# The order of the five score groups in the first attention of a four-layer kernel

## The chip, the cores and the metric

The kernel runs on one core of one Trainium2 chip. The metric is the device time of one execution in microseconds, the median of several runs. Besides it, one execution was taken by the hardware profiler; all rows of the trace come from that one.

## What is computed

Four layers, each with a residual: a first attention, an expert layer, a second attention, and the expert layer again. Only the first attention is touched by the change. Cut to that, the reference is:

```python
x = x + _L0_attn_a_ref(_layernorm(x), Wq, Wk, Wq2, Wk2, Wv, Wproj)   # x: (32, 256, 128), float32

def _L0_attn_a_ref(x, Wq, Wk, Wq2, Wk2, Wv, Wproj):                  # 16 heads of 8
    q, k, q2, k2, v = (proj(W) for W in (Wq, Wk, Wq2, Wk2, Wv))
    q, k, q2, k2 = rotary of each
    scores = einsum('bqhd,bkhd->bhqk', q, k)
    scores2 = einsum('bqhd,bkhd->bhqk', q2, k2)
    pattern = scores / 8 * (scores2 / 8)
    pattern = where(causal, pattern, 0.0)
    z = einsum('bhqk,bkhd->bhqd', pattern, v)
    y = z.transpose(0, 2, 1, 3).reshape(B, T, 128)
    return y @ Wproj.T
```

There is no softmax: the two score matrices are multiplied element by element, masked, and multiplied with the values.

## The kernel before

The kernel is a sequence of phases with a barrier between them: first attention, normalising for the experts, experts, loading rows and folding weights, second attention, and normalising and experts again. Every engine's program is written out by hand, and the engines meet through semaphores alone. Each engine runs its own instructions in the order in which its program lists them.

The first attention (`attention_a`) walks over the 32 batch elements. Element g is one *turn*: each of the five blocks (SyncE, GpSimd = POOL, ScalarE = ACT, VectorE = DVE, TensorE = PE) has its own function `turn`, whose order of steps is the schedule. `more` is the number of turns still to come, at most 3; steps that prepare later turns are left out at the end.

The causal scores of one element are cut into five *groups*, listed in `GROUPS`, and the number n of a group is its place in that list:

- "wide" (twice, one for each half of the heads): the first 128 keys against the last 128 queries. All of it is seen, so no mask is applied.
- "edge" (twice): keys 0 to 127 against queries 64 to 127, and keys 128 to 255 against queries 128 to 191. A mask is applied.
- "own" (the leftover): the first 64 keys against the first 64 queries, and the last 64 against the last 64, for both halves of the heads. A mask is applied, and the product with the values uses `own_v`, in which the values of the other 64 keys of each tile are zero.

Each group goes through the same steps, each on two buffers b = 0 and 1:

1. PE `scores(g, par, n)` (L654): first and second scores into PSUM. Waits until the first scores of the group before are copied, and, for the second scores, for an earlier product of DVE.
2. ACT `copy_first` (L432): the first scores to SBUF.
3. DVE `product` (L544): first times second scores into `patt`, which has three buffers (`LAG`).
4. POOL `mask` (L359), for edge and own only: `patt` times the causal mask, in place.
5. PE `z` (L682): `patt` times the values, added up in PSUM over the five groups. A wide group waits for DVE's product, an edge or own group for POOL's mask, and the own group for `own_v` as well.

PE's turn lists, in this order: scores 0, z 3 of the turn before, projection of the next element (second part), scores 1, z 4 of the turn before, values of the next element, scores 2, turning of the next element's queries and keys (`turn_side`, L643, which waits for POOL's `add`), z 0, scores 3, z 1, turning of x (`turn_xn`), scores 4, z 2, output projection of the turn before, projection of the element after next (first part).

POOL's turn lists: the second `add` of the rotated rows of the next element, mask of position 1, `own_values` of the next element (two multiplications that write `own_v`), masks of positions 3 and 4, the first `add` of the element after next. DVE's turn lists: product 0, residual add of an earlier element, rotation of the next element's second half, product 1, statistics of an earlier element, product 2, product 3, product 4, rotation of the first half. In turns 1 to 5 DVE also measures the rest of x, between products 2 and 3.

SP only issues the loads of x, weights and constants ahead of the loop. The last matmul that adds into z carries `stop`; in the list of before that is the last one of "own".

Of the kernel before, what the change touches and what calls it, by code (L numbers as in the profile page):

```python
# [22 lines left out]
P = 128  # L23
# [170 lines left out]
def attention_a(nc, sem, d, k):  # L194
# [4 lines left out]
    HALVES = QUADS // 2  # L199
    KINDS = 2  # L200
    Q = P // 2
    GROUPS = [("wide", 0), ("edge", 0), ("wide", 1), ("edge", 1), ("own", None)]
    STEPS = len(GROUPS)
    LAG = 3
    MASKED = [n for n, (form, half) in enumerate(GROUPS) if form != "wide"]
    MASKS = len(MASKED)
# [8 lines left out]
    with ExitStack() as ctx:  # L215
        def sb(name, shape, dt=F32):
            return ctx.enter_context(nc.sbuf_tensor(f"{name}_aa", shape, dt))
# [11 lines left out]
        own = sb("own", [P, 4])  # L229
# [7 lines left out]
        v = [sb(f"v{i}", [P, PER, QUADS * (4 * 32 + DH)]) for i in range(2)]  # L237
# [4 lines left out]
        own_v = [sb(f"own_v{i}", [P, PER, QUADS * (4 * 32 + DH)]) for i in range(2)]  # L242
# [43 lines left out]
        def plan(turn):  # L286
            for g in range(B):
                turn(g, g % 2, min(3, B - 1 - g))

        def group(g, n):  # L290
            return STEPS * g + n
# [4 lines left out]
        with nc.Block() as block:  # L296
# [48 lines left out]
            @block.gpsimd  # L345
            def _(pool):
                pool.memset(blank[:], 0.0).then_inc(blank_done, 1)
                for t in (*v, *own_v):
                    pool.memset(t[:], 0.0).then_inc(cleared, 1)
                pool.wait_ge(weights, 16 * 9)  # L350

                def add(g, t):
                    pool.wait_ge(terms_done, 3 * (PER * g + t + 1))
                    if g > 0:
                        pool.wait_ge(turned, 2 * g)
                    pool.tensor_tensor(roped[:, t, :, :, :].rearrange("p s h e -> p (s h e)"), straight[:, t, :, :].rearrange("p s e -> p (s e)"),  # L356
                                       crossed[:, t, :, :].rearrange("p s e -> p (s e)"), ALU.add).then_inc(roped_done, 1)

                def mask(g, n):  # L359
                    for b in range(2):  # L360
                        unit = patt[group(g, n) % LAG][:, b, :]
                        pool.wait_ge(patt_done, 2 * group(g, n) + b + 1)
                        if GROUPS[n][0] == "edge":
                            unit = unit.rearrange("p (s h q) -> p s h q", s=2, h=4)
                            seen = causal[:, 0:2, None, :].broadcast_to([P, 2, 4, Q])
                        else:
                            unit = unit.rearrange("p (h q) -> p h q", h=8)
                            seen = causal[:, 2, None, :].broadcast_to([P, 8, Q])
                        pool.tensor_tensor(unit, unit, seen, ALU.mult).then_inc(masked, 1)  # L369

                def own_values(g, par):
                    pool.wait_ge(v_copied, PER * g + PER)
                    for t in range(PER):
                        used, kept = (of[par][:, t, :].rearrange("p (q r) -> p q r", q=QUADS)[:, :, 0:4 * 32].rearrange(
                            "p q (c w) -> p q c w", c=4)[:, :, :, 0:DH] for of in (v, own_v))
                        pool.tensor_scalar(kept, used, sides[:, t:t + 1], None, ALU.mult).then_inc(own_v_done, 1)

                add(0, 0)
                add(0, 1)
                pool.wait_ge(cleared, 4)  # L380
                pool.wait_ge(own_done, 2)
                own_values(0, 0)
                add(1, 0)

                def turn(g, par, more):
                    if more:
                        add(g + 1, 1)
                    mask(g, 1)
                    if more:
                        own_values(g + 1, 1 - par)  # L390
                    mask(g, 3)
                    mask(g, 4)
                    if more >= 2:
                        add(g + 2, 0)

                plan(turn)
# [214 lines left out]
            def _(pe):  # L611
# [42 lines left out]
                def scores(g, par, n):  # L654
                    form, half = GROUPS[n]
                    keys, queries = k_t[par], q_t[par]
                    unit = 2 * group(g, n)
                    if n == 0:
                        pe.wait_ge(q_spread, 4 * g + 4)
                        pe.wait_ge(k_copied, g + 1)  # L660
                    if unit:
                        pe.wait_ge(first_copied, unit)
                    if form == "wide":
                        parts = [(slice(0, P), half, slice(0, P), slice(P, T), slice(0, 4 * P))]
                    elif form == "edge":
                        parts = [(slice(0, P), half, slice(0, P), slice(Q, P), slice(0, 4 * Q)),
                                 (slice(0, P), half, slice(P, T), slice(P, P + Q), slice(4 * Q, 8 * Q))]
                    else:
                        parts = [(out, h, cols, cols, slice(4 * Q * h, 4 * Q * h + 4 * Q)) for h in range(HALVES)
                                 for out, cols in ((slice(0, Q), slice(0, Q)), (slice(Q, P), slice(P + Q, T)))]  # L670
                    for i, (out, h, key_cols, query_cols, place) in enumerate(parts):
                        for kind in range(KINDS):
                            for b in range(2):
                                rows = slice(32 * (2 * b + kind), 32 * (2 * b + kind) + 32)
                                if i == 0 and kind and unit + b > 2:
                                    pe.wait_ge(patt_done, unit + b - 2)
                                room = p_second[(unit + b) % ROOMS] if kind else p_first[b]
                                mm = pe.matmul(room[out, place], keys[rows, h, key_cols], queries[rows, h, :, query_cols], start=True, stop=True)  # L678
                                if i == len(parts) - 1:
                                    mm.then_inc(second_done if kind else first_done, 1)  # L680

                def z(g, par, n):  # L682
                    form, half = GROUPS[n]
                    unit = patt[group(g, n) % LAG]
                    if form == "wide":
                        pe.wait_ge(patt_done, 2 * group(g, n) + 2)
                    else:
                        pe.wait_ge(masked, 2 * (MASKS * g + MASKED.index(n) + 1))
                    if form == "own":
                        pe.wait_ge(own_v_done, PER * g + PER)  # L690
                    if n == 0:
                        pe.wait_ge(v_copied, PER * g + PER)
                        if g > 0:
                            pe.wait_ge(z_copied, g)
                        else:
                            pe.wait_ge(blank_done, 1)
                        for c in range(4):
                            pe.matmul(p_z[32 * c:32 * c + 32, 0:T], blank[:, 0:32], blank[:], start=True, stop=False)
                    for b in range(2):
                        if form == "wide":  # L700
                            parts = [(v[par], 0, half, slice(P, T), 0, False)]
                        elif form == "edge":
                            parts = [(v[par], 0, half, slice(Q, P), 0, False), (v[par], 1, half, slice(P, P + Q), 4 * Q, False)]
                        else:
                            parts = [(own_v[par], t, h, cols, 4 * Q * h, t == 1 and h == 1 and b == 1) for h in range(HALVES)
                                     for t, cols in ((0, slice(0, Q)), (1, slice(P + Q, T)))]
                        for of_v, t, of, cols, place, ends in parts:
                            wide = cols.stop - cols.start
                            for c in range(4):
                                h = 4 * (2 * of + b) + c  # L710
                                mm = pe.matmul(p_z[32 * c:32 * c + 32, cols], of_v[:, t, 32 * h:32 * h + 32],  # L711
                                               unit[:, b, place + c * wide:place + (c + 1) * wide], start=False, stop=ends)
                    mm.then_inc(z_done, 1)
# [1369 lines left out]
```

## Time and profile before

| | us |
|---|---|
| median of the runs | 1306.7 |
| lowest of the runs | 1305.11 |
| the profiled execution | 1306.26 |
| its span, first to last instruction | 1304.5 |

The page gives, for each engine, the busy time and its share of the span; a timeline gives single groups of instructions with start, busy time, engine, line, operation, what is written and read, and in brackets the idle time of the engine just before and what ended it. Instructions on PE overlap, so the distance between the starts of two steps tells more than their busy times. Line numbers are those of the kernel as printed above.

### The profile page before, as it was taken

The page shows a single profiled execution, that of the slowest core. Times are in us where ns is not written, and L with a number is a line of the kernel's source. Part 1 is how long each engine was busy: PE and PEld are TensorE (multiplying, and loading weights), DVE is VectorE, ACT ScalarE, POOL GpSimd, SP SyncE. Part 2 cuts the span into 40 slices and gives each one's busy share as a digit, 9 for nine tenths or more (in the row PEclk, how much of TensorE's full clock was granted, in tenths as well). Part 3 has the DMA queues.
Part 4 walks back from the last instruction along what each step waited for, and adds up shares of the span by engine and source line. Part 5 has one row for each costly group of instructions (what it writes and reads, how often), then busy time and mean ns, then how long its engine had stood idle before and what let it go on. Part 6 is the DMA issues. An engine that isn't in the chain of part 4 may idle for free. (4 is left out here: it accounts for less than half of the span.)

```text
span 1304.5 us, 36665 instructions
## 1 busy us (share of the span) xinstructions
PE 1049.0 (80%) x14370; PEld 725.1 (56%) x14370; DVE 843.9 (65%) x2732; ACT 666.3 (51%) x1390; POOL 741.4 (57%) x683
## 2 busy tenths in 40 slices
PE   4999999999999954479999932939995448899992
PEld 1555556556565532157767731828883215676772
DVE  4787677676767667888884005856666788888400
ACT  3777777777777637122333403847665712223340
POOL 2887888888888710137778860004440013777786
PEclk9999999999999976579999965959997657999997
DMA  7000000000000025113343335000003510334333
GB/s 182 20 4 3 3 3 4 4 3 3 3 3 4 3 80 170 53 27 54 61 70 61 63 31 130 0 0 1 2 2 86 172 48 26 56 65 67 62 61 31
DMA packets 84614, 56.01 MB, mean 43 GB/s; under 512 B 13472, under 2 KB 76448, under 8 KB 84448
## 3 DMA queue, kind: packets, MB, share of 16 engines
q1 hardware_dynamic: 61920, 36.92, 10.2%
q0 software_dynamic: 22528, 16.79, 9.7%
q8 instruction: 114, 1.87, 0.6%
q14 instruction: 52, 0.43, 0.1%
HBM read 28.53 MB, written 25.17 MB: 41 GB/s over the span
## 5 line engine op out<-in xcount | busy, mean ns | idle before, releaser
L552 DVE TENSOR_TENSOR patt_aa<-p_second_aa,first_aa 128x512 f32<-128x512 f32 x320 | 205.6, 684 | 115.8 <-ACT first_aa L438 73.2
L1456 POOL DMA_INDIRECT rows_e<-norm_rows,index_e x128 | 127.9, 999 | 240.0 <-DVE index_e L1172 202.2
L369 POOL TENSOR_TENSOR patt_aa<-patt_aa,causal_aa 128x512 f32<-128x512 f32 x192 | 240.5, 1277 | 36.3 <-DVE patt_aa L552 36.3
L438 ACT ACTIVATE first_aa<-p_first_aa 128x512 f32<-128x512 f32 x320 | 173.7, 595 | 115.1 <-PE p_first_aa L678 115.0
L678 PE MATMUL p_first_aa<-q_t_aa,k_t_aa 32*128 32x256 f32 (+2 forms) x1280 | 189.6, 445 | 8.3 <-ACT first_aa L438 8.3
L678 PE MATMUL p_second_aa<-q_t_aa,k_t_aa 32*128 32x256 f32 (+2 forms) x1280 | 195.7, 444 | 0.0
L1294 PE MATMUL p_h_e<-rows_t_e,w_e 128*128 128x512 f32 x256 | 137.7, 654 | 0.2
L1304 PE MATMUL p_y_e<-w_e,hid_e 128*128 128x128 f32 x1024 | 135.2, 275 | 0.0
L1372 PE MATMUL p_cnt_e<-reach_e,ones_e 128*128 128x240 bf16 x448 | 83.9, 319 | 63.6 <-DVE reach_e L1218 63.6
L678 PEld LDWEIGHTS p_first_aa<-q_t_aa,k_t_aa 32*128 32x128 f32 (+1 forms) x1280 | 85.1, 162 | 84.0 <-ACT first_aa L438 42.3
L1423 ACT ACTIVATE hid_e<-p_h_e,b_e 128x512 f32<-128x512 f32 x128 | 87.9, 687 | 81.0 <-PE p_h_e L1294 81.0
L1304 PEld LDWEIGHTS p_y_e<-w_e,hid_e 128*128 128x128 f32 x1024 | 124.6, 192 | 0.0
L356 POOL TENSOR_TENSOR roped_aa<-straight_aa,crossed_aa 128x512 f32<-128x512 f32 x64 | 81.7, 1276 | 64.7 <-DVE crossed_aa L541 62.6
L1465 POOL DMA_INDIRECT ffn_rows<-yb_e,index_e x64 | 102.2, 1597 | 26.9 <-issue 19.8
L1465 POOL DMA_INDIRECT out<-yb_e,index_e x64 | 101.9, 1592 | 27.0 <-issue 19.9
L1413 ACT ACTIVATE rows_t_e<-p_t_e,bias,gain 128x512 f32<-128x512 f32 x32 | 25.1, 783 | 157.1 <-PE p_t_e L1285 157.1
L1372 PEld LDWEIGHTS p_cnt_e<-reach_e,ones_e 128*128 128x128 bf16 x448 | 39.2, 107 | 104.8 <-DVE reach_e L1218 81.8
L678 PEld LDWEIGHTS p_second_aa<-q_t_aa,k_t_aa 32*128 32x128 f32 (+1 forms) x1280 | 91.6, 163 | 6.0 <-DVE patt_aa L552 3.0
L1294 PEld LDWEIGHTS p_h_e<-rows_t_e,w_e 128*128 128x128 f32 x256 | 70.8, 315 | 30.9 <-issue 25.9
L711 PEld LDWEIGHTS p_z_aa<-patt_aa,v_aa 128*32 128x32 f32 x3072 | 57.8, 109 | 47.2 <-issue 24.4
L711 PE MATMUL p_z_aa<-patt_aa,v_aa 128*32 128x64 f32 (+1 forms) x3072 | 82.0, 240 | 0.5 <-POOL patt_aa L369 0.5
L425 ACT ACTIVATE q_t_aa<-p_turn_aa,own_aa 128x512 f32<-128x512 f32 x128 | 80.8, 690 | 0.5 <-PE p_turn_aa L651 0.5
(267 smaller groups left out, 2124.7 us busy)
## 6 DMA issues: line engine op xcount, KB each, us to landing
norm_rows<-norm_n SPq DMA_DIRECT2D x32, 256.0 KB, 2.4
w_e<-L_ffn_w SPq DMA_DIRECT2D x32, 256.0 KB, 2.9
ffn_rows<-x SPq DMA_DIRECT2D x8, 512.0 KB, 3.2
x<-ffn_rows SPq DMA_DIRECT2D x8, 512.0 KB, 7.4
out<-x SPq DMA_DIRECT2D x8, 512.0 KB, 3.2
rows_e<-norm_rows,index_e POOLq DMA_INDIRECT x128
b_e<-L_ffn_b SPq DMA_DIRECT2D x16, 64.0 KB, 3.8
ffn_rows<-yb_e,index_e POOLq DMA_INDIRECT x64
```

The lines of the kernel that those rows point to most:

```text
L356: pool.tensor_tensor(roped[:, t, :, :, :].rearrange("p s h e -> p (s h e)"), straight[:, t, :, :].rearrange("p s e -> p (s e)"), crossed[: ...
L369: pool.tensor_tensor(unit, unit, seen, ALU.mult).then_inc(masked, 1)
L438: act.activation(first[group(g, n) % 2][:, b, :], p_first[b][:], ACT.Identity).then_inc(first_copied, 1)
L552: dve.tensor_tensor(patt[of % LAG][:, b, :], p_second[unit % ROOMS][:], first[of % 2][:, b, :], ALU.mult).then_inc(patt_done, 1)
L678: mm = pe.matmul(room[out, place], keys[rows, h, key_cols], queries[rows, h, :, query_cols], start=True, stop=True)
L711: mm = pe.matmul(p_z[32 * c:32 * c + 32, cols], of_v[:, t, 32 * h:32 * h + 32], unit[:, b, place + c * wide:place + (c + 1) * wide], start ...
L1294: pe.matmul(p_h[m % 2][:], w1[par][:, f:F:FC], rows_t[:, h * 512:(h + 1) * 512], start=True, stop=True).then_inc(up_done, 1)
L1304: mm = pe.matmul(p_y[t // 4][:, (t % 4) * D:(t % 4 + 1) * D], hid[:, f, t * P:(t + 1) * P], w2[par][:, f, :], start=False, stop=(f == FC - 1))
L1372: mm = pe.matmul(p_cnt[:, 0:SPAN * CANDS], ones[:], reach[:, q // 2, :, (q % 2) * SPAN:(q % 2 + 1) * SPAN], start=(q == 0), stop=(q == TIL ...
L1423: act.activation(hid[:, f, h * 512:(h + 1) * 512], p_h[m % 2][:], ACT.Gelu_apprx_tanh, bias=b1[par][:, f:f + 1]).then_inc(gelu_done, 1)
L1456: pool.indirect_dma_start(rows[lpar][:, j, :], None, norm_rows, bass.IndirectOffsetOnAxis(ap=list_of(l, lpar)[:, j:j + 1], axis=0)).then_i ...
L1465: pool.indirect_dma_start(ffn_rows, bass.IndirectOffsetOnAxis(ap=list_of(c, par)[:, j:j + 1], axis=0), yb[par][:, j, :], None, compute_op= ...
```

## The change

The order of the list `GROUPS` becomes wide, own, edge, wide, edge. The steps of every turn name their groups by position, so all five engines follow. POOL's second mask in a turn is now that of position 2 in place of 3. The `stop` flag moves to the last matmul of the last edge group, as that is now the last to add into z.

```diff
-    GROUPS = [("wide", 0), ("edge", 0), ("wide", 1), ("edge", 1), ("own", None)]
+    GROUPS = [("wide", 0), ("own", None), ("edge", 0), ("wide", 1), ("edge", 1)]
     STEPS = len(GROUPS)
     LAG = 3
     MASKED = [n for n, (form, half) in enumerate(GROUPS) if form != "wide"]
...
                     mask(g, 1)
                     if more:
                         own_values(g + 1, 1 - par)
-                    mask(g, 3)
+                    mask(g, 2)
                     mask(g, 4)
                     if more >= 2:
                         add(g + 2, 0)
...
                         elif form == "edge":
-                            parts = [(v[par], 0, half, slice(Q, P), 0, False), (v[par], 1, half, slice(P, P + Q), 4 * Q, False)]
+                            parts = [(v[par], 0, half, slice(Q, P), 0, False), (v[par], 1, half, slice(P, P + Q), 4 * Q, half == 1 and b == 1)]
                         else:
-                            parts = [(own_v[par], t, h, cols, 4 * Q * h, t == 1 and h == 1 and b == 1) for h in range(HALVES)
+                            parts = [(own_v[par], t, h, cols, 4 * Q * h, False) for h in range(HALVES)
                                      for t, cols in ((0, slice(0, Q)), (1, slice(P + Q, T)))]
```

## Rows read from the trace of the kernel before

**Rows 1.** The page, part 1: busy us, share of the span, instructions.

```profile
PE 1049.0 (80%) x14370; PEld 725.1 (56%) x14370; DVE 843.9 (65%) x2732; ACT 666.3 (51%) x1390; POOL 741.4 (57%) x683
```

**Rows 2.** Windows: stretch, its length, busy us of each engine, granted clock, DMA.

```profile
core 0: us, PE busy (x) PEld busy (x) DVE busy (x) ACT busy (x) POOL busy (x), PEclk, DMA share, GB/s
...
110.00:436.00 326.00, 321.14 (x7264) 191.12 (x7256) 234.24 (x461) 241.85 (x505) 268.92 (x242) 1.00 0.01 3
...
440.00:458.00 18.00, 16.11 (x387) 10.52 (x384) 11.08 (x21) 11.78 (x24) 12.70 (x12) 1.00 0.01 3
...
462.70:466.00 3.30, 2.76 (x80) 2.29 (x80) 0.00 (x0) 0.38 (x1) 0.00 (x0) 0.50 0.00 0
```

**Rows 3.** Waits from 110 to 436 us: us in total, times, longest.

```profile
PEld p_z_aa L711 <- POOL patt_aa L369: 18.2, 24, 0.8
...
PE p_first_aa L678 <- ACT first_aa L438: 4.9, 24, 0.2
```

**Rows 4.** PE timeline of one turn: S0, Z3, Z4, values, turning, Z1, xn, S4, Z2, output, S0.

```profile
205.92 0.70 PE L678 MATMUL p_first_aa<-q_t_aa,k_t_aa 32*128 32x512 f32 x2
...
206.99 0.65 PE L711 MATMUL p_z_aa<-patt_aa,v_aa 128*32 128x64 f32 x32
...
209.63 1.10 PE L711 MATMUL p_z_aa<-patt_aa,own_v_aa 128*32 128x64 f32 x64
210.54 0.62 PE L639 MATMUL p_misc_aa<-w_v_aa,xn_t_aa 128*32 128x128 f32 x16
...
212.29 0.66 PE L651 MATMUL p_turn_aa<-ident,roped_aa 128*128 128x128 f32 x4
...
215.05 0.65 PE L711 MATMUL p_z_aa<-patt_aa,v_aa 128*32 128x64 f32 x32
215.63 0.44 PE L619 MATMUL p_misc_aa<-ident,xn_aa 128*128 128x128 f32 x2
216.27 0.43 PE L678 MATMUL p_first_aa<-q_t_aa,k_t_aa 32*64 32x256 f32 x2 [0.20 <-ACT first_aa L438]
...
217.54 0.64 PE L711 MATMUL p_z_aa<-patt_aa,v_aa 128*32 128x128 f32 x16
218.00 0.62 PE L723 MATMUL p_misc_aa<-w_proj_aa,z_t_aa 128*32 128x128 f32 x16
...
219.41 0.70 PE L678 MATMUL p_first_aa<-q_t_aa,k_t_aa 32*128 32x512 f32 x2
```

**Rows 5.** PE timeline: the first scores of turns 0, 7 and 30.

```profile
27.40 1.22 PE L678 MATMUL p_first_aa<-q_t_aa,k_t_aa 32*128 32x512 f32 x2
...
124.96 0.70 PE L678 MATMUL p_first_aa<-q_t_aa,k_t_aa 32*128 32x512 f32 x2
...
435.30 0.70 PE L678 MATMUL p_first_aa<-q_t_aa,k_t_aa 32*128 32x512 f32 x2
```

**Rows 6.** POOL timeline of the same turn: add, mask 1, own values, masks 3 and 4.

```profile
210.66 1.28 POOL L356 TENSOR_TENSOR roped_aa<-straight_aa,crossed_aa 128x512 f32<-128x512 f32 x1 [1.38 <-DVE crossed_aa L541]
211.90 2.51 POOL L369 TENSOR_TENSOR patt_aa<-patt_aa,causal_aa 128x512 f32<-128x512 f32 x2
214.37 1.20 POOL L376 TENSOR_SCALAR own_v_aa<-v_aa,sides_aa 128x128 f32<-128x128 f32 x2
216.54 5.01 POOL L369 TENSOR_TENSOR patt_aa<-patt_aa,causal_aa 128x512 f32<-128x512 f32 x4 [0.97 <-DVE patt_aa L552]
```

**Rows 7.** DVE timeline of the same turn: product 0, rotation, product 1.

```profile
207.71 1.29 DVE L552 TENSOR_TENSOR patt_aa<-p_second_aa,first_aa 128x512 f32<-128x512 f32 x2 [0.30 <-ACT first_aa L438]
...
209.24 0.68 DVE L537 TENSOR_TENSOR straight_aa<-p_turn_aa,rope_aa 128x512 f32<-128x512 f32 x1
...
210.50 1.27 DVE L552 TENSOR_TENSOR patt_aa<-p_second_aa,first_aa 128x512 f32<-128x512 f32 x2
```

**Rows 8.** POOL's and PE's timelines at the end of the stage: last masks, last products.

```profile
457.69 4.99 POOL L369 TENSOR_TENSOR patt_aa<-patt_aa,causal_aa 128x512 f32<-128x512 f32 x4 [2.13 <-DVE patt_aa L552]
...
460.26 0.65 PE L711 MATMUL p_z_aa<-patt_aa,v_aa 128*32 128x64 f32 x32 [0.47 <-POOL patt_aa L369]
462.74 1.94 PE L711 MATMUL p_z_aa<-patt_aa,own_v_aa 128*32 128x64 f32 x64 [1.83 <-POOL patt_aa L369]
```

## The prediction

> **What bounds the kernel now.** I read the page first, then the windows by stage, then the waits of the stage that the change touches, then each engine's timeline of one turn there. The page names TensorE (PE) as the busiest engine, 80% of a 1304.5 us span [rows 1], but that is a mean over eight phases. The change touches one of them, the first attention, which loops over 32 batch elements ("turns") in roughly the first 465 us. In that stage PE is busy 321.14 of 326 us at the full granted clock, while POOL is busy 268.92 and VectorE (DVE) 234.24 [rows 2]. The stage is PE's. The waits say the same more sharply: in 24 turns PE's matmuls wait 4.9 us in all, 0.2 a turn, for ScalarE's (ACT) copy of a first-score group; the other PE entry, 18.2 us for a mask, is on the weight loads (PEld), which run ahead, and the matmul behind them starts as soon as its turn comes [rows 3].
>
> So the turn has to be read as a sequence in PE's order. I take the turn that starts at 205.92; the next starts at 219.41, 13.49 us later [rows 4], and so do the others: 23 turns from 124.96 to 435.30 make 310.34/23 = 13.49 [rows 5]. I write S0 to S4 for the five score groups, Z0 to Z4 for the products of the masked pattern with the values, each by its position in the list; Z3 and Z4 of a turn run early in the next one. Times from here on count from the start of S0. Before, POOL masks positions 1, 3 and 4: mask 1 at 5.98, then the own values for the next turn at 8.45, then masks 3 and 4 back to back from 10.62, over at 15.63 [rows 6]. Those last two are not wanted until Z3 and Z4 in the next turn. That is why a POOL busy four fifths of the time holds nobody up.
>
> **What the change moves.** The work is the same: as many matmuls, copies, products and masks. No DMA and no queue on SP is touched; the loads of x and of the constants are issued as before. What moves is which group is at which place. The leftover group ("own") goes from position 4 to 1, edges from 1 and 3 to 2 and 4, the second wide from 2 to 3. So POOL's masks now belong to positions 1, 2 and 4, and Z2, which was a wide product that waited for DVE alone, is now an edge product that waits for POOL's second mask. The wait is old in kind but new in place, and on PE it stands ahead of the output projection of the turn before, of the next projection P0, and of the next S0.
>
> *When is mask 2 ready?* POOL's order is: add (rotated rows, second half), mask 1, own values, mask 2. The add starts at 210.66, which is 4.74 in the turn, behind a DVE chain that the change leaves alone: product of S0 at 1.79, the rotation from 3.32, the product of S1 at 4.58 [rows 6, 7]. From there, by start-to-start times: add 1.24 (to 211.90), mask pair 2.47 (to 214.37), own values 1.20 less an overlap of 0.03 with what follows, as between add and mask, so 1.17, and a further mask pair 2.51 [rows 6]. Sum: 4.74 + 1.24 + 2.47 + 1.17 + 2.51 = 12.13. The product of S2 is no limit: S0's began 0.72 after its scores ended (1.07 to 1.79) and took 1.29 [rows 4, 7], so S2's, whose scores end at 6.37, should be over by about 8.4, an estimate, long before POOL is free at 9.62. PE starts 0.07 us behind a mask's end (half of 4.99 from 457.69 is over at 460.19, PE starts at 460.26) or 0.06 (all of it over at 462.68, PE at 462.74) [rows 8]; I take 0.07. So Z2 can start at 12.20.
>
> *When would PE come to Z2?* S2 still ends at 6.37, where the turning of queries and keys begins [rows 4]: its last quarter waits for the first product of S1, which DVE reaches at 4.58 whatever PE does [rows 7]. So a shorter Z3 or Z4 in the first half buys nothing. From 6.37 to Z1 it was 2.76, and with a wide group in place of an edge it stays so, since both stream the same columns (four matmuls of 512, or eight of 256); Z1 at 9.13. Z1 is now the leftover: 0.91 (209.63 to 210.54) against 0.58 for an edge (215.05 to 215.63). The turning of x takes 0.44, so S4 starts at 10.48, where the copy of S3 is already there: the 0.20 that S4 waited before goes away. S4 takes between the 1.07 of a group without a wait (205.92 to 206.99) and the 1.27 that the last group took with one in its midst (216.27 to 217.54) [rows 4]. PE comes to Z2 at 11.6 to 11.8, and stands there 0.4 to 0.6 us. This is the step on which the sign hangs: everything that PE gains or loses between S2 and Z2 is swallowed by this wait.
>
> *The new turn.* Z2 at 12.20, an edge product 0.58, then output projection and P0 as before, 218.00 to 219.41, 1.41 [rows 4]: the next S0 at 14.19 against 13.49, +0.70. Bounds: the edge product up to 0.65 (busy time of its row), the own values 1.13 to 1.20, the release 0.06 or 0.07: +0.65 to +0.80. I take 0.70. For 23 equal turns that is +16.1 us (15.0 to 18.4).
>
> *The other turns.* Turns 0 to 6 took 124.96 - 27.40 = 97.56, 13.94 each [rows 5], since DVE also measures the rest of x there. If the new ones are 14.19 as well, the wait at Z2 covers that extra work and each costs 0.25; if the extra stays on top, 0.70. Turn 30 lacks parts of a turn and is put with them: eight turns at the midpoint 0.47, +3.8 us (2.0 to 5.6).
>
> *The tail.* Before, the last product is the leftover's, behind the last mask, at 462.74; it takes 1.94 us where it takes 1.10 in mid-loop [rows 4, 8], as PE had idled 1.83 and the granted clock of that stretch is 0.50, the 1.2 GHz level [rows 2]. Now the last is an edge product, 0.65 in the row at 460.26; the last mask ends about where it did. This gives back 0 to 1.3 us; I take 1.0, nearer to the rows' difference.
>
> Sum: 16.1 + 3.8 - 1.0 = +18.9 us on the profiled execution's 1306.26, that is 1325. The median of the runs shown, 1306.7, lies 0.4 above that execution, so the forecast is 1.4% over it.
>
> *Does the clock hold?* The new wait leaves PE idle about 0.6 us of 14.2 per turn. Between 440 and 458 PE is already idle 1.89 of 18 us, and the granted clock of that stretch is 1.00, 2.4 GHz [rows 2]. The Trainium skill ("TensorE: Matmul & The Clock Gate", section "A second HAM failure mode: psum-queue depth-cycling") speaks against this change: it tells of a kernel whose short PE idles between groups of matmuls made the clock swing between its levels. By that rule the stage would lose far more than the wait itself (rival C has the price); by the row it loses nothing, and I go by the row.
>
> **Rivals.** *A, forecast:* mask 2 ends last before Z2: 1325, own range 1322 to 1330 (all lower bounds, all upper bounds).
>
> *B, not slower: mask 2 is ready when PE comes.* Then PE alone sets the turn: Z2 at 11.6 + 0.58 + 1.41 = 13.6, +0.1 a turn, and with the tail's gain 1308 to 1309. It decides if POOL ends 0.6 us sooner than 12.13, for instance if the DVE chain to the add were that much shorter. Were the first half to shorten as well by what Z3 and Z4 lose there (0.12 from 0.58 to 0.46, and 0.33 from 0.91 to 0.58), the turn would be near 13.15 and the time near 1295: faster, but by less than 2%. Speaking for it: POOL's idle of 0.97 ahead of mask 3 [rows 6] becomes usable. Against: own values already stand directly behind mask 1, and that chain of 4.74 + 7.39 us contains no idle time of POOL.
>
> *C, the clock falls in the loop.* PE's work in a turn is about 13.3 us; the leftover product took 1.94 in place of 1.10 at the lower level [rows 4, 8]. Each tenth of the turn's matmuls at the lower level costs at most 1.3 us a turn, some 40 us over 31 turns: 1345 and more. Against it stands the stretch from 440 to 458.
>
> *D, the wait is longer than I work out.* It passes 2% when each turn costs another 0.25 us, a wait at Z2 of about 0.9, for instance if masks run slower beside other DVE operations than they do now: 1333 to 1338. Against: pairs take 2.47 to 2.51 start to start and in busy time alike, beside products and without [rows 6, 8].
>
> **How the numbers follow.** A 0.79, B 0.10, C 0.03, D 0.08. The predicted time is A's. A range that leaves out no more than 2 in 10 is A widened by the bounds and the lower part of D: 1316 to 1334. About 2% is what a measurement of this kernel can tell from no change; that line lies at 1306.7 x 1.02 = 1332.8, just above A. Faster by over 2%, below 1280.6: none of the cases reaches it, 0.01 for what I do not see. Slower by over 2%: C, D and a little of A's upper edge, 0.12. Within: 0.87.
>
> **What would show it.** In the changed profile: a PE wait for POOL's mask ahead of the product at the end of each turn, 0.4 to 0.6 us; turns of 14.1 to 14.3 in mid-loop; PE's 0.2 us wait for ACT ahead of S4 gone; POOL's order add, mask, own values, mask without idle time between; S2 still ending near 6.4; the granted clock at 1.00 through the stage; the later phases as long as before. The forecast is wrong if turns are 13.6 or less (mask 2 is early, B), if matmuls double in time (C), or if the chain to POOL's add moves away from 4.74.

## The result and the profile after

The changed kernel takes 1323.53 us (median), the kernel before 1306.32: a ratio of 1.0133, 95% interval 1.012 to 1.0146. One of the four runs of the kernel before took 2558.77 us, and the ratio is taken without it. The forecast was 1325, no change by 2%, range 1316 to 1334. The profiled execution took 1322.68 us with a span of 1320.9, against 1306.26 and 1304.5: 16.4 us more in both.

The page of the kernel after, part 1 (busy us, share of the span, instructions):

```profile
PE 1049.3 (79%) x14370; PEld 721.5 (55%) x14370; DVE 848.0 (64%) x2732; ACT 660.6 (50%) x1390; POOL 739.9 (56%) x683
```

The windows view of the kernel after, over the same stretch as in [rows 2] (length, busy us of PE, PEld, DVE, ACT and POOL, granted clock, DMA share and GB/s):

```profile
110.00:436.00 326.00, 311.20 (x7004) 182.99 (x7008) 224.53 (x442) 228.48 (x487) 255.61 (x230) 1.00 0.01 3
```

The waits of the kernel after in that stretch (us in total, times, longest), those of PE's matmuls at Z2 and ahead of the first scores:

```profile
PE p_z_aa L711 <- POOL patt_aa L369: 10.3, 23, 0.5
...
PE p_first_aa L678 <- ACT first_aa L438: 3.8, 22, 0.2
```

The page's busy times and counts are those of [rows 1]: the work is the same. In 326 us PE got through 7004 matmuls where it did 7264, at the same clock. Less was done because PE now waits: 10.3 us in 23 turns, 0.45 a turn, for a POOL mask. In [rows 3] no PE entry names POOL. That entry is the new wait at Z2.

One turn of the kernel after in PE's timeline: S0, an edge product in the first half and the values behind it, turning, Z1, turning of x, S4, Z2, output, P0, next S0 (start us, busy us, and in brackets the idle time ahead and what ended it):

```profile
212.22 0.70 PE L678 MATMUL p_first_aa<-q_t_aa,k_t_aa 32*128 32x512 f32 x2
...
215.90 0.65 PE L711 MATMUL p_z_aa<-patt_aa,v_aa 128*32 128x64 f32 x32
216.37 0.62 PE L639 MATMUL p_misc_aa<-w_v_aa,xn_t_aa 128*32 128x128 f32 x16
...
218.60 0.66 PE L651 MATMUL p_turn_aa<-ident,roped_aa 128*128 128x128 f32 x4
...
221.35 1.10 PE L711 MATMUL p_z_aa<-patt_aa,own_v_aa 128*32 128x64 f32 x64
222.38 0.44 PE L619 MATMUL p_misc_aa<-ident,xn_aa 128*128 128x128 f32 x2
222.75 0.48 PE L678 MATMUL p_first_aa<-q_t_aa,k_t_aa 32*128 32x256 f32 x2
...
224.38 0.65 PE L711 MATMUL p_z_aa<-patt_aa,v_aa 128*32 128x64 f32 x32 [0.44 <-POOL patt_aa L369]
224.85 0.62 PE L723 MATMUL p_misc_aa<-w_proj_aa,z_t_aa 128*32 128x128 f32 x16
225.29 1.04 PE L629 MATMUL p_turn_aa<-w_qk_aa,xn_t_aa 128*32 128x512 f32 x8
226.26 0.70 PE L678 MATMUL p_first_aa<-q_t_aa,k_t_aa 32*128 32x512 f32 x2
```

POOL's timeline of the kernel after in the same turn: add, mask 1, own values, mask 2.

```profile
216.97 1.26 POOL L356 TENSOR_TENSOR roped_aa<-straight_aa,crossed_aa 128x512 f32<-128x512 f32 x1 [1.59 <-DVE crossed_aa L541]
218.20 2.50 POOL L369 TENSOR_TENSOR patt_aa<-patt_aa,causal_aa 128x512 f32<-128x512 f32 x2
220.69 1.17 POOL L376 TENSOR_SCALAR own_v_aa<-v_aa,sides_aa 128x128 f32<-128x128 f32 x2
221.83 2.49 POOL L369 TENSOR_TENSOR patt_aa<-patt_aa,causal_aa 128x512 f32<-128x512 f32 x2
```

The four POOL steps have no idle time between them, and the last is over at 224.32, 12.10 after S0. PE is free at 224.38 - 0.44 = 223.94, which is 11.72, and starts 0.06 behind the mask. The turn is 14.05 long against 13.49 [rows 4]. S4's wait for ACT is gone, as forecast (222.75 carries no mark). The 0.17 a turn that is left in the waits for ACT's copy now sits ahead of S2, in the half that DVE paces, where it costs nothing: the turning starts at 6.38 as it did at 6.37.

**Where the 16.4 us lie.** PE's timeline of the kernel after, S0 of turns 0, 7 and 30 (before: [rows 5]):

```profile
26.55 1.22 PE L678 MATMUL p_first_aa<-q_t_aa,k_t_aa 32*128 32x512 f32 x2
...
127.92 0.70 PE L678 MATMUL p_first_aa<-q_t_aa,k_t_aa 32*128 32x512 f32 x2
...
451.05 0.70 PE L678 MATMUL p_first_aa<-q_t_aa,k_t_aa 32*128 32x512 f32 x2
```

DVE's timeline of the kernel after, its first instruction of the next phase, which I take as the end of the stage:

```profile
482.61 0.06 DVE L163 MEMSET eps_n<- 128x1 f32 x1 [1.04 <-PEq L80]
```

The same row of the kernel before:

```profile
468.26 0.06 DVE L163 MEMSET eps_n<- 128x1 f32 x1 [1.04 <-PEq L80]
```

| stretch | before | after | difference | forecast |
|---|---|---|---|---|
| up to S0 of turn 0 | 27.40 | 26.55 | -0.85 | 0 |
| turns 0 to 6 | 97.56 | 101.37 | +3.81 | +3.3 (7 x 0.47) |
| turns 7 to 29 | 310.34 | 323.13 | +12.79 | +16.1 |
| turn 30 to the end of the stage | 32.96 | 31.56 | -1.40 | -0.5 (+0.5 - 1.0) |
| all that follows | 836.2 | 838.3 | +2.1 | 0 |

The last line is code that the change doesn't touch. Over the ten profiled kernels of this study that remainder (span less the end of the stage) lies between 836.2 and 838.3, without order: the run that lengthens the stage most has 838.2, the next one 836.4, the kernel before 836.2. I read it as the spread of single executions, as I do the first line (the start varies by about 1 us in the same way), and judge the experiments by their turns as well as by their times.

### The profile page after: what moved, and what is told of

Its sections match the earlier page's. It is cut to its first block and busy times, and to the rows that moved or that the text cites. A ratio compares the mean times of both kernels' runs of the same rounds, so it can differ in the third digit from the quotient of the medians.

```text
span 1320.9 us, 36665 instructions
## 1 busy us (share of the span) xinstructions
PE 1049.3 (79%) x14370; PEld 721.5 (55%) x14370; DVE 848.0 (64%) x2732; ACT 660.6 (50%) x1390; POOL 739.9 (56%) x683
## 5 line engine op out<-in xcount | busy, mean ns | idle before, releaser
L678 PE MATMUL p_first_aa<-q_t_aa,k_t_aa 32*128 32x256 f32 (+2 forms) x1280 | 181.9, 444 | 7.4 <-ACT first_aa L438 7.2
L678 PEld LDWEIGHTS p_first_aa<-q_t_aa,k_t_aa 32*128 32x128 f32 (+1 forms) x1280 | 79.8, 162 | 83.2 <-ACT first_aa L438 47.6
L678 PEld LDWEIGHTS p_second_aa<-q_t_aa,k_t_aa 32*128 32x128 f32 (+1 forms) x1280 | 94.3, 163 | 7.1 <-DVE patt_aa L552 3.9
```

## The experiments

All edits are made to the changed kernel. Every one of them computes the whole output. Where a kernel adds instructions, they do work twice or write to a spare buffer. A new buffer or semaphore shifts line numbers by one to three. The kernel before, run beside them, had a median of 1306.6.

**1. Is it the wait, or PE's order?** Rival to the wait: the turn is longer because the leftover product now stands in the second half, which PE paces. In the first run POOL makes mask 2 ahead of the own values, so that it is early by some 1.2 us, and PE's order stays that of the change:

```diff
                     mask(g, 1)
+                    mask(g, 2)
                     if more:
                         own_values(g + 1, 1 - par)
-                    mask(g, 2)
```

> The changed kernel, but on POOL the mask of position 2 stands ahead of the own values of the next turn. Mask theory: mask 2 ends at about 10.95 in the turn in place of 12.1, before PE comes to its product at 11.7; the turn is 13.6 us, 1308 us in all (1306 to 1311). Order theory: 1322 to 1325.

Measured: 1310.06 us, ratio 1.0027 (1.0017 to 1.0037). POOL's timeline of one turn of this kernel, whose S0 starts at 208.11:

```profile
214.08 4.98 POOL L369 TENSOR_TENSOR patt_aa<-patt_aa,causal_aa 128x512 f32<-128x512 f32 x4
219.03 1.19 POOL L376 TENSOR_SCALAR own_v_aa<-v_aa,sides_aa 128x128 f32<-128x128 f32 x2
```

PE's timeline of the same turn, Z2 and the next S0:

```profile
219.84 0.65 PE L711 MATMUL p_z_aa<-patt_aa,v_aa 128*32 128x64 f32 x32
...
221.72 0.70 PE L678 MATMUL p_first_aa<-q_t_aa,k_t_aa 32*128 32x512 f32 x2
```

Masks 1 and 2 are one group of four, over at 219.06. Z2 comes at 219.84 with no mark of a wait, and the turn is 221.72 - 208.11 = 13.61. So of the change's 0.56 a turn, 14.05 - 13.61 = 0.44 is the wait and 13.61 - 13.49 = 0.12 is PE's own order. The own values, done 1.2 later, hold nobody up: they are wanted in the next turn.

The second run leaves POOL alone and moves Z2 on PE behind the output projection and P0, two steps that need no mask:

```diff
                     scores(g, par, 4)
-                    z(g, par, 2)
                     if g > 0:
                         output(g - 1)
                     if more >= 2:
                         projection(g + 2, 0)
+                    z(g, par, 2)
```

> The changed kernel, but on TensorE the product of position 2 stands behind the output projection and the next projection. Mask theory (the wait for POOL's second mask, in front of that work, sets the turn): PE reaches the product about 13.1 us into the turn, after the mask ended at 12.1, so the wait is gone and PE's own work sets the turn: 13.6 us in place of 14.05, 1308 us in all (1306 to 1311). Order theory (the leftover product in the second half of the turn makes PE's sequence longer, and the wait only shows it): the work is all still there, 1322 to 1325.

Measured: 1315.93 us, ratio 1.0067 (1.0051 to 1.0084), and a turn of 13.76: slower than expected, by a second wait that stood behind the first. PE's timeline, output, P0 and Z2:

```profile
223.62 0.65 PE L723 MATMUL p_misc_aa<-w_proj_aa,z_t_aa 128*32 128x128 f32 x16
224.29 1.06 PE L629 MATMUL p_turn_aa<-w_qk_aa,xn_t_aa 128*32 128x512 f32 x8
225.15 0.66 PE L711 MATMUL p_z_aa<-patt_aa,v_aa 128*32 128x64 f32 x32
```

and ACT's spread of the turned queries, which empties the PSUM tile that P0 writes:

```profile
222.89 1.26 ACT L425 ACTIVATE q_t_aa<-p_turn_aa,own_aa 128x512 f32<-128x512 f32 x2
```

Z2 waits for nothing now, but P0 comes 0.67 behind the output projection where it was 0.44: the spread ends at 224.15, and P0 may not start before it (L625). What the wait at Z2 had covered is late next. The rest of the miss is in turns 5 and 6, below.

**2. How the time follows the wait.** Two runs make mask 2 later: the own values are written twice, once for both tiles and once for the first tile alone. The second writing waits for the first. The diff is that of both tiles; the other run has these lines for the first tile alone:

```diff
+                        pool.tensor_scalar(kept, used, sides[:, t:t + 1], None, ALU.mult).then_inc(own_once, 1)
+                        pool.wait_ge(own_once, PER * g + t + 1)
                         pool.tensor_scalar(kept, used, sides[:, t:t + 1], None, ALU.mult).then_inc(own_v_done, 1)
```

> The changed kernel, with each of the two own-value multiplications of a turn made twice (the second waits for the first). POOL has over 2 us of idle time per turn, so by POOL's load alone this costs nothing. Mask theory: the second mask ends some 1.25 us later, and every turn grows by that, to 15.3 us; 30 turns make +37 us, 1360 us (1354 to 1367). Order theory: 1321 to 1327.

> The changed kernel with one of the two own-value multiplications made twice, half the step of the run with both. Mask theory: the second mask ends 0.70 us later, turn 14.75 in place of 14.05. If the granted clock stays at 1.00 with TensorE idle about 1.15 us a turn, the total is 1344 (1340 to 1348); if the clock falls in some turns, as it did with 1.8 us idle, it is above 1350.

Measured, both tiles: 1403.99 us, ratio 1.0745 (1.0699 to 1.079), far over its forecast. One tile: 1340.71 us, 1.0263 (1.0245 to 1.0282), in its range. First one tile. PE's timeline, a Z2:

```profile
232.92 0.65 PE L715 MATMUL p_z_aa<-patt_aa,v_aa 128*32 128x64 f32 x32 [1.13 <-POOL patt_aa L370]
```

and the windows view of the middle of the stage:

```profile
135.00:430.00 295.00, 268.78 (x6056) 157.79 (x6040) 194.04 (x382) 197.44 (x420) 234.97 (x220) 1.00 0.01 3
```

Then both tiles. PE's timeline, two turns' Z2 and the P0 behind the later one:

```profile
232.16 0.66 PE L714 MATMUL p_z_aa<-patt_aa,v_aa 128*32 128x64 f32 x32 [1.82 <-POOL patt_aa L370]
...
247.59 0.72 PE L714 MATMUL p_z_aa<-patt_aa,v_aa 128*32 128x64 f32 x32 [1.83 <-POOL patt_aa L370]
248.92 1.95 PE L632 MATMUL p_turn_aa<-w_qk_aa,xn_t_aa 128*32 128x512 f32 x8
```

and the windows view, a stretch around the first of these Z2 and one behind the second:

```profile
136.00:236.00 100.00, 86.14 (x1934) 50.36 (x1927) 62.13 (x122) 63.65 (x136) 80.26 (x79) 1.00 0.01 3
...
247.90:251.20 3.30, 3.30 (x54) 1.64 (x47) 0.41 (x2) 0.05 (x1) 2.11 (x2) 0.52 0.00 0
```

Idle times at Z2 of 0.44, 1.13 and 1.83 go with turns of 14.05, 14.74 and 15.43: each 0.69 more of POOL work ahead of mask 2 is 0.69 more of turn. That is what a wait on the path does, and a wait with slack wouldn't. It holds only while the clock holds. With both tiles, many turns take about 17.07 (turns 3 to 5 and 14 to 29, with 17.04 to 17.23; turn 13 is in between): the granted clock is 0.52 behind the wait, near the 1.2 GHz level, and P0 takes 1.95 where it takes 1.04. This is rival C's mechanism. At 0.44 and 1.13 the granted clock is 1.00 through the loop; at 1.83 it is 1.00 from 136 to 236, and then falls in many turns. The Trainium skill ("TensorE: Matmul & The Clock Gate", section "A second HAM failure mode: psum-queue depth-cycling") describes such a swing of the clock from short idles of PE; here it shows at 1.83 us and not at 1.13.

**3. A cost that I had not seen: DVE beside POOL's mask.** The S0 rows of turns 0 to 6 hide an uneven spread. From P0 to P0, turn 5 took 13.92 before and takes 16.01 after, while turns 4 and 6 gained 0.31 and 0.56. In turn 5 DVE makes the last statistics of x (L506 to L512) between its products 2 and 3. DVE's timeline there in the kernel after, two of these instructions:

```profile
106.60 1.41 DVE L508 TENSOR_TENSOR msum_aa<-halves 128x46 f32<-128x46 f32 x1
107.93 1.27 DVE L510 TENSOR_TENSOR gap_aa<-gap_aa 128x46 f32<-128x46 f32 x1
```

POOL's timeline of the kernel after, mask 2 of the same turn:

```profile
106.64 2.51 POOL L369 TENSOR_TENSOR patt_aa<-patt_aa,causal_aa 128x512 f32<-128x512 f32 x2
```

DVE's timeline of the kernel before, the same two:

```profile
106.48 0.24 DVE L508 TENSOR_TENSOR msum_aa<-halves 128x46 f32<-128x46 f32 x1
106.64 0.20 DVE L510 TENSOR_TENSOR gap_aa<-gap_aa 128x46 f32<-128x46 f32 x1
```

The same two instructions take 1.41 and 1.27 in place of 0.24 and 0.20, and end at 108.01 and 109.20, within 0.1 us of the end of one of POOL's two mask instructions (half and all of 2.51 from 106.64: 107.9 and 109.15). Before, POOL's own values were over at 105.20 + 1.17 = 106.37 and its next mask began at 107.77, so that DVE had this time to itself. Product 3 comes some 2.1 us later in the turn (109.36 in place of 107.00, in a turn that starts 0.30 later), and PE waits for it in S4 (PE's timeline of the kernel after):

```profile
110.10 0.48 PE L678 MATMUL p_second_aa<-q_t_aa,k_t_aa 32*128 32x256 f32 x1 [1.84 <-DVE patt_aa L552]
```

The theory: a small DVE operation whose two inputs are both in SBUF is held until POOL's running instruction is over; one with a single SBUF input is not. Test: one such operation in each turn, of either kind in turn, behind product 3, where mask 2 runs beside it.

```diff
                     product(g, 3)
+                    if g % 2:
+                        dve.tensor_scalar(spare[:, g, :], causal[:, 0, 0:16], 2.0, None, ALU.mult)
+                    else:
+                        dve.tensor_tensor(spare[:, g, :], causal[:, 0, 0:16], causal[:, 2, 0:16], ALU.mult)
```

> The changed kernel, with one small DVE operation (128x16) more per turn behind the product of position 3, while POOL runs a mask: in even turns a product of two SBUF tensors, in odd turns one SBUF tensor times a constant. Port theory (a DVE operation with two SBUF inputs waits until POOL's running instruction ends): the even ones take 0.4 to 1.3 us and end with POOL's mask, the odd ones 0.05 to 0.15. Rival (the long statistics operations of turn 5 had another reason): both under 0.2. The total stays at 1323 within 3, as DVE idles 1.5 us there.

Measured: 1324.27 us, as the changed kernel. The view of the two source lines (ns: least, median, most; first and last start), of the added instructions:

```profile
L603 DVE TENSOR_SCALAR spare_aa<-causal_aa x16: 165/1094/1103, 53.4 to 477.0; 128x16 f32<-128x16 f32 x16
...
L605 DVE TENSOR_TENSOR spare_aa<-causal_aa x16: 1011/1094/1104, 39.6 to 464.8; 128x16 f32<-128x16 f32 x16
```

DVE's timeline, one of them:

```profile
225.91 1.09 DVE L603 TENSOR_SCALAR spare_aa<-causal_aa 128x16 f32<-128x16 f32 x1
```

POOL's timeline, mask 2 of the same turn:

```profile
224.46 2.51 POOL L370 TENSOR_TENSOR patt_aa<-patt_aa,causal_aa 128x512 f32<-128x512 f32 x2
```

Half of the theory fell. Sixteen columns take 1.09 us beside the mask, and the DVE row ends at 227.00 where the mask ends at 226.97: it is held until POOL is done. But the operation with one SBUF input is held just as long. All sixteen products and fourteen of the sixteen multiplications by a constant began while a mask instruction ran, and ended 0.03 us behind it; the two that no mask ran beside took 0.17. The Trainium skill ("SBUF — State Buffer", section "Who interferes with whom") counts both kinds, two inputs in SBUF and a tensor_scalar in a two-port mode, among those that share a port pair with POOL under an exclusive lock; these rows agree with it, and with the price of the rest of a POOL instruction, not of a share of the port.

The last run here moves the statistics of turn 5 behind product 3, and puts a third kind, a bn_stats of sixteen columns, in each turn:

```diff
-                        if g == LATER.stop - 1:
-                            vary(2)
                     product(g, 3)
+                    if g == LATER.stop - 1:
+                        vary(2)
+                    dve.bn_stats(spare[:, g, :], causal[:, 0, 0:16])
```

> The changed kernel, with DVE's last statistics in turn 5 moved behind the product of position 3, and one bn_stats (128x16, one SBUF input) more per turn at the place where the small operations of the port run stood. Port theory (DVE operations that need POOL's port wait until POOL's instruction ends): the long statistics no longer hold up the product of position 3, turn 5 to 6 is about 15 us in place of 16.85 and the total 1321 to 1323; bn_stats, like the many in the loop, takes under 0.2 us beside the mask. Rival (every DVE operation on SBUF alone waits): bn_stats takes about 1.1 us, as the other two did.

Measured: 1320.67 us, 0.3 under its range, ratio 1.011 (1.0091 to 1.0128); from P0 to P0 turn 5 takes 14.04 in place of 16.01 (between the starts of POOL's second add, as the expectation counts it, 14.87 in place of 16.85). So the late product 3 was the cost of that turn. The view of the bn_stats's source line (columns as above):

```profile
L602 DVE BATCH_NORM_STATS2 spare_aa<-causal_aa x32: 164/168/174, 39.4 to 473.1; 128x6 f32<-128x16 f32 x32
```

It is never held, though it stands behind product 3 as the others did, in 30 of the 32 turns with a mask beside it (222.05 in the turn whose mask 2 runs from 220.61 for 2.51). The same section of the Trainium skill says that an operation with one SBUF input outside the two-port modes doesn't meet POOL; bn_stats agrees.

Not every instruction of POOL holds DVE. In the run of experiment 2 that writes one tile twice, the statistics of turn 5 fall beside POOL's own-value multiplications, which have one tensor input where a mask has two. DVE's timeline there, the same two operations as above:

```profile
110.87 0.24 DVE L512 TENSOR_TENSOR msum_aa<-halves 128x46 f32<-128x46 f32 x1
111.03 0.20 DVE L514 TENSOR_TENSOR gap_aa<-gap_aa 128x46 f32<-128x46 f32 x1
```

and POOL's:

```profile
110.39 1.31 POOL L380 TENSOR_SCALAR own_v_aa<-v_aa,sides_aa 128x128 f32<-128x128 f32 x2
```

They take 0.24 and 0.20, as with POOL idle, and that kernel's turn 5 takes 14.86 where its other turns take 14.74. So the agreement with the Trainium skill that is noted above holds for the masks; beside the own-value multiplications, which read SBUF too, these rows show no such hold. What the statistics cost thus depends on which POOL instruction they meet, though the longer wait at Z2 in that kernel can cover some delay as well.

In experiment 1's second run the same delay cost more. Turns 5 and 6 together (P0 to P0) took 28.24 before, 30.90 after, and 32.23 there. The windows view of that kernel, a stretch in turn 5 behind PE's wait for product 3:

```profile
111.60:114.90 3.30, 3.30 (x60) 1.86 (x52) 2.39 (x5) 1.46 (x4) 2.50 (x2) 0.52 0.00 0
```

and PE's timeline, that wait and P0:

```profile
110.25 0.48 PE L678 MATMUL p_second_aa<-q_t_aa,k_t_aa 32*128 32x256 f32 x1 [1.84 <-DVE patt_aa L552]
...
111.80 1.95 PE L629 MATMUL p_turn_aa<-w_qk_aa,xn_t_aa 128*32 128x512 f32 x8
```

The clock fell here too, to 0.52 as in the run with both tiles. The wait ahead of it is 1.84 us long, as long as the one that the kernel after has there, behind which the clock stayed at 1.00. The port run had this wait too, again 1.84 long; there the clock was 0.50 from 113.5 to 115.0 and turn 5 took 17.55. In the first run of experiment 4 the wait was 2.01, and the clock stayed at 1.00. So the length of one wait doesn't decide it, and what does is open.

**4. A version without the waits.** Z2 is put where nothing is late: into the next turn, as Z3 and Z4 already are. First that alone (the kernel with three moves, which its expectation names, comes after it):

```diff
                     scores(g, par, 0)
                     if g > 0:
-                        z(g - 1, 1 - par, 3)
+                        z(g - 1, 1 - par, 2)
...
                     scores(g, par, 1)
                     if g > 0:
+                        z(g - 1, 1 - par, 3)
                         z(g - 1, 1 - par, 4)
...
-                    z(g, par, 2)
...
                 plan(turn)
+                z(B - 1, 1, 2)
                 z(B - 1, 1, 3)
```

> As the kernel with three moves, but with the turning of x and DVE's statistics where the changed kernel has them: only the products of positions 2 and 3 are moved into the next turn. The mask wait is gone here too; the next projection should wait for ScalarE's spread, as in the first run: turn 13.4 to 13.6 us, 1306 to 1312.

Measured: 1312.16 us (one run), and a turn of 13.67, both just above the forecast; again P0 is 0.67 behind the output projection: with Z2 gone from its place, P0 is early and waits for ACT's spread. The next run adds the two remedies that the other runs pointed to: the turning of x ahead of Z1, and the statistics of turn 5 behind product 3 (moved as in the last run of experiment 3). On top of the diff above:

```diff
                     scores(g, par, 3)
-                    z(g, par, 1)
                     if more >= 2:
                         turn_xn(g + 2)
+                    z(g, par, 1)
                     scores(g, par, 4)
```

> The changed order, with three moves on TensorE and DVE: the product of position 2 goes into the next turn behind its first scores, that of position 3 behind the scores of position 1, and the turning of x ahead of the product of position 1; DVE's last statistics in turn 5 go behind the product of position 3. Mask theory with the limits seen in the first runs (the next projection waits for ScalarE's spread of the queries; the first half of the turn is paced by DVE): nothing waits for the second mask, the spread is ready earlier, turn 13.1 to 13.4 us, 1298 to 1304 in all, below the kernel before. Rival (another chain takes over at once, such as DVE's last product into the next rotation): turn 13.5 or more, 1306 or more.

Measured: 1301.86 us, ratio 0.9965 (0.9951 to 0.9978): 0.35% below the kernel before, clear of the noise but no change by 2%, and well below the changed kernel. PE's output, P0 and the second projection:

```profile
214.31 0.65 PE L723 MATMUL p_misc_aa<-w_proj_aa,z_t_aa 128*32 128x128 f32 x16
214.77 1.04 PE L629 MATMUL p_turn_aa<-w_qk_aa,xn_t_aa 128*32 128x512 f32 x8
...
217.72 1.06 PE L629 MATMUL p_turn_aa<-w_qk_aa,xn_t_aa 128*32 128x512 f32 x8 [0.24 <-DVE crossed_aa L541]
```

P0 follows 0.46 behind, and the turn is 13.39, 0.10 below the kernel before. The wait that is left, 0.24 of the second projection for DVE's rotation, is the next one in the row. The stage ends at 462.76 against 468.26. Of these 5.5 us, turns 7 to 29 give 2.1 (308.26 in place of 310.34), turns 0 to 6 give 2.0 (95.59 in place of 97.56), the tail with turn 30 gives 0.5, and 1.0 is the start, which varies by as much from one execution to another. What the early turns gain by, I have not taken apart.

## Why the prediction was right, step by step

- **Mask 2 at 12.13, the step that decides.** Measured 12.10. The chain that carried it was right to 0.03 in every term: add at 4.74 (4.75), four POOL steps without a gap. The two doublings show that this chain ends last: 0.69 of POOL work is 0.69 of turn.
- **PE at Z2 at 11.6 to 11.8.** Measured 11.72, with 0.44 of wait (0.4 to 0.6 forecast). Without the wait PE would start Z2 at 11.73 (experiment 1's first run). This step held because the gain of S4's lost wait and the longer Z1 were both counted: Z1 costs 1.03 in place of 0.58, and from the turning of x to Z2's turn it is 1.56 in place of 1.91. Some of it is luck: Z1 was forecast at 0.91 and took 1.03, the turning of x at 0.44 and took 0.37, and the two errors mostly cancel.
- **The step that was mis-sized: the edge product, 0.58.** It measures 0.47, and so the turn 14.05 in place of 14.19; 23 turns cost +12.8 in place of +16.1. I had read 0.58 from a row in front of the turning of x [rows 4], and part of that belongs to the successor. The rows above show it: an edge product takes 0.47 ahead of the values and 0.47 ahead of the output projection, both with 128*32 weights, and the own product takes 1.03 ahead of the 128*128 turning of x where it took 0.91 ahead of the values [rows 4]. So a start-to-start time is the price of a pair. The turn's miss of 0.14 is 0.11 from this and 0.04 from Z2's start (12.16 against 12.20). That the weights of the successor are the reason is my reading of the shapes; no run varied them alone. (Ahead of the second projection, whose weights are 128*32, an edge product took 0.57 as well, 206.99 to 207.56 in the kernel before. But that projection starts 0.15 behind the end of DVE's rotation at 207.41, so that a wait may be what shows there.) The wide product's 0.46 ahead of the same output projection [rows 4] was the better row.
- **Rival B, mask 2 in time.** It did not come, but its own sum was right where the run with mask 2 first made it true: a turn of 13.6 (measured 13.61), and 1308 to 1309 in all, against 1310.06 measured. Its faster variant, in which the first half shortens too, did not show: the turning starts at 6.38 as before.
- **Rival C, the clock.** Not at 0.44, as the row of [rows 2] said. The price was no exaggeration: with 1.83 of idle per turn it came.
- **Turns 0 to 6: +3.3 forecast, +3.8 measured, right by accident.** Turns 0 to 4 gained 1.16 in all: 0.56 in turn 0, -0.34 in turn 1, and 0.31 or 0.32 in each of turns 2 to 4, which now take the 14.05 of mid-loop. This is the case in which the new wait covers DVE's extra work (0.25 forecast). Turn 6 gained the full 0.56. Turn 5 gained 2.09, of which 1.97 is gone when the statistics are moved. The prediction had "masks run slower beside other DVE operations" as rival D; it was the other way round: DVE's operations run slower beside masks. I had asked what the change does to each engine's order, but not which pairs of instructions it brings to run at the same time.
- **The tail: -0.5 with turn 30, -1.4 measured.** Turn 30 grew by 0.23 (0.47 forecast), and what follows it gave back 1.63, more than the bounds of 0 to 1.3 allowed. The last edge product takes its 0.65 at full speed, although PE idles longer ahead of it than before (PE's timeline of the kernel after; before: [rows 8]):

```profile
478.76 0.65 PE L711 MATMUL p_z_aa<-patt_aa,v_aa 128*32 128x64 f32 x32 [2.31 <-POOL patt_aa L369]
```

From the start of the last product to ACT's copy of the result it is 0.72 in place of 2.00, the 1.3 of the upper bound. The term left out the output projection behind it, which had run at the lower clock too [rows 2]: it takes 0.65 in place of 1.02, and the step 0.4 less. So the term was right in sign and mechanism, and too small. Why the clock fell behind 1.83 of idle before and not behind 2.31 here stays open.

The sum of 18.9 came out as 14.4 at the end of the stage. Of the gap, 3.3 is from the turns of mid-loop, 0.9 from turn 30 and the tail and 0.9 from the start; turns 0 to 6 took 0.5 of it back. With the 2.1 of the untouched phases, which no step forecast, it is 16.4: by that much the total came nearer to the forecast by luck.

## What to carry to other kernels

When a step is moved up in one engine's order, follow its last input to the end of the chain that makes it (here 12.10 against 11.72), and then look for the next wait behind the one that you remove: of the four versions here that removed this one, two ran into ACT's spread. Read a start-to-start price with the successor that it will have, not with the one that the row happens to show. And list which instructions of DVE and POOL will newly run side by side: a 0.2 us operation became 1.3 to 1.4 here, on the path.

## What the runs showed of the hardware

- Short DVE operations from SBUF to SBUF (tensor_tensor of 46 or 16 columns, and tensor_scalar of 16 columns, f32) that meet a running POOL mask end within 0.1 us of the end of its instruction: most took 1.0 to 1.4 us in place of 0.17 to 0.24. Beside POOL's own-value multiplications two of them took 0.24 and 0.20. A bn_stats of 16 columns took 0.17 in all 32 turns, 30 of them with a mask beside it. No run asked which of the two holds the other when DVE is first.
- The granted clock stayed at 1.00 with 0.44 and with 1.13 us of PE idle per turn of 14 to 15 us, and fell to about 0.5 behind the idle in many of the turns with 1.83, each of those costing 17.07 - 15.43 = 1.64 us more. A single wait of 1.84 went with either level, and waits of 2.01 and 2.31 with no fall.
